# Local attention: softmax denominators from ScalarE row sums of the first scores, spread over the heads' rows by a bf16 matmul

### What does this kernel compute?

```python
HEADS, DIM_HEAD, WINDOW, QK_SCALE = 8, 64, 64, 8.0

def local_attention(q, k, v):            # blocks of 64; each looks at its own and the one before
    ...
    sim = jnp.einsum('bhwid,bhwjd->bhwij', bq, bk)
    mask = (i < j) | (i > j + WINDOW) | (j == -1)
    sim = jnp.where(mask, -jnp.finfo(sim.dtype).max, sim)
    attn = jax.nn.softmax(sim, axis=-1)
    out = jnp.einsum('bhwij,bhwjd->bhwid', attn, bv)

def _layer(x, wqkv, qs, ksc, wo, lg, lb, w1, b1, w2, b2):
    h = shift_token(x)
    q, k, v = jnp.split(h @ wqkv, 3, axis=-1)     # then split into heads
    q, k = rotary_xpos(l2norm(q) * qs, l2norm(k) * ksc)
    o = local_attention(q, k, v).transpose(0, 2, 1, 3).reshape(b, n, INNER)
    x = x + o @ wo
    ...                                            # shift, layer norm, gated GELU, w2
```

### Which lines change?

The tile of ones and the 128x256 reciprocals are gone. Instead, as soon as VectorE has a pair's row maxima, ScalarE takes exponents of the first scores, with the negated maximum as bias, and sums them along the row (`accum_out`); the exponents themselves are thrown away. VectorE inverts the 16 columns of sums and splits them into three bf16 parts as it does with the maxima. Two matmuls turn them into rows, ScalarE copies the rows to SBUF, eight bf16 matmuls with `sel3` spread each head's row over its 64 partitions in banks 2 and 3, and ScalarE copies that 128x1024 tile to SBUF. What is left for each pair is one multiplication. The banks of the first scores now come free only after both the maxima and the sums; the turns of all four engines are written anew (one line of each shown). In the other attention a wait on the maxima is added at the first exponents.

```diff
--- before.py
+++ after.py
@@ -78,31 +78,32 @@
...
-        "0010011010010011101001011101000010011111101000000111111010100100010001111110100000011111101001101001"
+        "0101010110000101110100101101000100011111101000000111111010100100100001111110100000011111101001101001"
...
@@ -297,6 +298,7 @@
         rstd = [sbuf(f"rstd{s}", [P, 16]) for s in S]
         negmax = [sbuf(f"negmax{s}", [P, TT, 8 * P], BF16) for s in S]
         spare = [sbuf(f"spare{s}", [P, TT, P], BF16) for s in S]
+        shares = [sbuf(f"shares{s}", [P, TT, P], BF16) for s in S]
         choice = [sbuf(f"choice{s}", [P, TT, P], BF16) for s in S]
         maxima = [sbuf(f"maxima{s}", [P, 64]) for s in S]
         minus_half = sbuf("minus_half", [P, 16])
@@ -686,6 +688,8 @@
                         act.activation(placed_to(s, 1, n, 0), placed(s, 1, 0), ACT.Identity,
                                        bias=w["ones_rows"][:, 0:1]).then_inc(*sig("q_copied", s).up())
                     elif stage == "unit":
+                        if n == 0:
+                            act.wait_ge(*sig("max_taken", s).next(act, 8))
                         act.wait_ge(*sig("st_ready", s).next(act))
                         if n >= 4 and n % 2 == 0:
                             act.wait_ge(*sig("pv_done", s).next(act))
@@ -980,7 +984,7 @@
 
 
 
-            return carve(s, 1024, 1024, TT * VL, 640, 640, 128, 16, 16, 1024, 258)
+            return carve(s, 1024, 1024, TT * VL, 640, 640, 128, 16, 16, 1024, 258, 128, 16, 640)
 
         def shift_scalar(act, step):
 
@@ -1029,6 +1033,7 @@
                         pe.wait_ge(*sig("v_copied", s).next(pe))
                     if pair >= 2:
                         pe.wait_ge(*sig("max_taken", s).next(pe))
+                        pe.wait_ge(*sig("sums_taken", s).next(pe))
                     at = pair * SEQ
                     both = [(bank(s, first + hh), slice(64 * hh, 64 * hh + 64)) for hh in range(2)]
                     for o, q0, k0, n in ((0, 0, 0, P), (P, P, 64, LOOK)):
@@ -1080,23 +1087,37 @@
 
                 pr = loc_probs(s, pair)
                 v = loc_buf(s)[2]
-                o = bank(s, 2 + pair % 2).rearrange("p (two q) -> p two q", two=2)
-                for part in range(2):
-                    for kt, q0, z, at in ((0, 0, LOOK, 0), (1, P, SEQ, LOOK)):
-                        for hh in range(2):
-                            va = kt * VL + (2 * pair + hh) * 64
-                            last = pe.matmul(o[64 * hh:64 * hh + 64, part, q0:z], v[:, va:va + 64] if part == 0 else ones_sq[:, 0:64],
-                                             pr[:, hh, at:at + z - q0], start=part == 0 and kt == 0, stop=part == 1 and kt == 1, skip_group_check=True)
+                o = bank(s, 2 + pair % 2, SEQ)
+                for kt, q0, z, at in ((0, 0, LOOK, 0), (1, P, SEQ, LOOK)):
+                    for hh in range(2):
+                        va = kt * VL + (2 * pair + hh) * 64
+                        last = pe.matmul(o[64 * hh:64 * hh + 64, q0:z], v[:, va:va + 64], pr[:, hh, at:at + z - q0],
+                                         start=kt == 0, stop=kt == 1, skip_group_check=True)
                 last.then_inc(*sig("o_ready", s).up())
 
             for s in (yield start + 36):
                 pe.wait_ge(*sig("k_copied", s).next(pe))
                 shift_scores(s, 0)
+            for s in (yield start + 36.5):
+                pe.wait_ge(*sig("max_split", s).next(pe))
+                for t in range(TT):
+                    last = pe.matmul(bank(s, 2, P, t * P), shares[s][:, t, :], w["identb"][:], start=True, stop=True)
+                last.then_inc(*sig("maxrow_ready", s).up())
+            for s in (yield start + 37.5):
+                pe.wait_ge(*sig("k_copied", s).next(pe))
+                rows_ = loc_buf(s)[10].bitcast(BF16)
+                for pair in range(4):
+                    for hh in range(2):
+                        last = pe.matmul(bank(s, 2 + pair // 2, SEQ, pair % 2 * SEQ)[64 * hh:64 * hh + 64],
+                                         w["sel3"][0:64, 2 * pair + hh, 0:64], rows_[0:64], start=True, stop=True)
+                last.then_inc(*sig("maxrow_ready", s).up())
             for pair in range(1, 4):
                 for s in (yield start + 36 + 3 * pair):
                     pe.wait_ge(*sig("exp_done", s).next(pe))
                     scores(s, pair)
                     shift_scores(s, pair)
+                    if pair == 1:
+                        pe.wait_ge(*sig("spread_copied", s).next(pe))
                     if pair == 3:
                         pe.wait_ge(*sig("heads_copied", s).next(pe))
                     weigh(s, pair - 1)
@@ -1143,7 +1164,7 @@
             yield from shift_scalar(act, start + 0.5)
             for t in range(TT):
                 for s in (yield start + 4.6 + 9 * t):
-                    qT, kT, v, a0, a1, rows_, rr, _, sq, _ = loc_buf(s)
+                    v, sq = loc_buf(s)[2], loc_buf(s)[8]
                     act.wait_ge(*sig("qkv_made", s).next(act))
                     act.activation(sq[:, 0:1024], psum[s][:, 0:1024], ACT.Square).then_inc(*sig("square_ready", s).up())
                     act.activation(v[:, t * VL:(t + 1) * VL], bank(s, 2), ACT.Identity).then_inc(*sig("v_copied", s).up())
@@ -1154,11 +1175,31 @@
                         act.wait_ge(*sig("qkT_ready", s).next(act))
                         dst = loc_buf(s)[part].rearrange("p (c n) -> p c n", c=4)[:, :, t * P:(t + 1) * P]
                         act.activation(dst, src, ACT.Identity).then_inc(*sig("q_copied" if part == 0 else "k_copied", s).up())
+            for pair in range(4):
+                first = 0 if pair % 2 == 0 else 2
+                for s in (yield start + 24.5 + 1.8 * pair):
+                    den, junk = loc_buf(s)[11], loc_buf(s)[12].bitcast(BF16)[:, pair % 2 * 640:(pair % 2 + 1) * 640]
+                    act.wait_ge(*sig("max_taken", s).next(act))
+                    for t, o, n in ((0, 0, P), (1, P, LOOK)):
+                        for hh in range(2):
+                            h = 2 * pair + hh
+                            last = act.activation(junk[:, o * 2 + hh * n:o * 2 + hh * n + n], bank(s, first + hh, n, o), ACT.Exp, bias=loc_max(s)[:, t, h:h + 1],
+                                                  accum_out=den[:, 8 * t + h:8 * t + h + 1])
+                    last.then_inc(*sig("sums_taken", s).up())
             for s in (yield start + 34.5):
                 act.wait_ge(*sig("maxrow_ready", s).next(act))
                 act.activation(loc_buf(s)[5].bitcast(BF16), bank(s, 3, SEQ), ACT.Identity)\
                    .then_inc(*sig("k_copied", s).up())
             for pair in range(4):
+                if pair == 1:
+                    for s in (yield start + 37):
+                        act.wait_ge(*sig("maxrow_ready", s).next(act))
+                        act.activation(loc_buf(s)[10].bitcast(BF16), bank(s, 2, SEQ), ACT.Identity)\
+                           .then_inc(*sig("k_copied", s).up())
+                    for s in (yield start + 38):
+                        act.wait_ge(*sig("maxrow_ready", s).next(act))
+                        act.activation(loc_buf(s)[8], psum[s][:, 2 * BANK:4 * BANK], ACT.Identity)\
+                           .then_inc(*sig("spread_copied", s).up())
                 for s in (yield start + 36 + 3 * pair):
                     act.wait_ge(*sig("st_ready", s).next(act))
                     act.activation(loc_probs(s, pair), psum[s][:, 0:2 * BANK].rearrange("p (h q) -> p h q", h=2)[:, :, 0:LOOK + P], ACT.Exp)\
@@ -1212,6 +1253,15 @@
                         dve.tensor_tensor(s3[:, :, 0:32], x3[:, :, 32:64], cs(1, 0, 32), ALU.mult)
                         dve_done(dve, dve.tensor_tensor(s3[:, :, 32:64], x3[:, :, 0:32], cs(1, 32, 64), ALU.mult))
                         dve.tensor_tensor(c3, c3, s3, ALU.add).then_inc(*sig("terms_ready", s).up())
+            def three_rows(s, src, tile):
+
+                rest = maxima[s][:, 32:48].rearrange("p (t n) -> p t n", t=TT)
+                twice = lambda a: a.unsqueeze(2).to_broadcast([P, TT, 2, 8])
+                d = [tile[s][:].rearrange("p t (two r) -> p t two r", two=2)[:, :, :, 8 * part:8 * part + 8] for part in range(3)]
+                dve_done(dve, dve.tensor_copy(d[0], twice(src)))
+                dve_done(dve, dve.tensor_tensor(rest, src, d[0][:, :, 0], ALU.subtract))
+                dve_done(dve, dve.tensor_copy(d[1], twice(rest)))
+                dve.tensor_tensor(d[2], twice(rest), d[1], ALU.subtract).then_inc(*sig("max_split", s).up())
             for pair in range(4):
                 first = 0 if pair % 2 == 0 else 2
                 for s in (yield start + 24 + 1.8 * pair):
@@ -1225,21 +1275,20 @@
                        .then_inc(*sig("max_taken", s).up())
             for s in (yield start + 31.5):
                 dve.wait_ge(*sig("max_taken", s).next(dve, 4))
```

(22 more changed lines are left out.)

### What does the profiler show before the change?

One profiled execution on the slowest core, in us unless ns is written; L12 is line 12 of the kernel. 1 busy time (PEld: TensorE's weight loads), 2 busy tenths in 40 slices (PEclk: granted clock), 3 DMA queues, 4 the chain that ended last, 5 costly groups with the idle time before them and its releaser, 6 DMA issues.

```text
span 8180.0 us, 100770 instructions
## 1 busy us (share of the span) xinstructions
PE 5450.8 (67%) x40706; PEld 3666.6 (45%) x40706; DVE 4941.3 (60%) x9904; ACT 2671.0 (33%) x4244; POOL 1667.0 (20%) x1806
## 2 busy tenths in 40 slices
PE   1678636786367863678636786367864688646886
PEld 0446424464244642456424564245542455424554
DVE  6663576635766457664576645766457654576545
ACT  0334313343133431334313343133431334313343
POOL 3220142201322014210142101421014210132101
PEclk7889768897688976889768898688886888768888
DMA  2000000000000000000000000000000000000000
GB/s 78 1 1 1 2 2 1 1 1 1 2 1 1 1 2 2 1 1 1 1 2 1 1 1 1 2 1 1 1 1 2 1 1 1 3 1 1 1 1 2
DMA packets 20226, 26.35 MB, mean 3 GB/s; under 512 B 4400, under 2 KB 16560, under 8 KB 19504
## 3 DMA queue, kind: packets, MB, share of 16 engines
q1 hardware_dynamic: 19760, 19.90, 0.7%
HBM read 17.80 MB, written 2.10 MB: 2 GB/s over the span
## 4 chain that ended last, share of the span: by engine, by line
PE 51%; DVE 32%; ACT 9%; POOL 4%; issue 3%; SPq 0%; DMA 0%; DVEq 0%; POOLq 0%; ACTq 0%
PE psum L1478 5%; PE psum L1009 5%; PE psum L422 5%; PE psum L1460 5%; PE psum L1088 3%; DVE maxima L899 3%; PE psum L802 3%; DVE arena L1241 3%; ACT arena L695 3%; PE psum L1052 2%; PE psum L404 2%; PE psum L826 2%; POOL rstd L382 2%; DVE arena L473 2%; PE psum L741 2%
## 5 line engine op out<-in xcount | busy, mean ns | idle before, releaser
L381 POOL TENSOR_SCALAR rstd<-mv 128x2 f32<-128x2 f32 (+3 forms) x496 | 99.0, 200 | 5560.3 <-DVE mv L368 3407.8
L404 PE MATMUL psum<-ident,tok 128*128 128x128 f32 x416 | 109.3, 354 | 922.0 <-DVE tok L511 521.0
L695 ACT ACTIVATE arena<-psum 128x1024 f32<-128x1024 f32 (+1 forms) x512 | 496.5, 970 | 423.1 <-PE psum L826 422.8
L899 DVE TENSOR_REDUCE maxima<-psum 128x4 f32<-128x1024 f32 (+1 forms) x512 | 572.4, 1149 | 63.0 <-PE psum L775 62.0
L1009 PE MATMUL psum<-L0f_wqkv,arena 128*128 128x512 f32 x768 | 456.0, 740 | 163.6 <-DVE arena L1214 136.2
L1241 DVE RECIPROCAL arena<-psum 128x256 f32<-128x256 f32 x256 | 449.1, 1754 | 141.2 <-PE psum L1088 137.6
L1460 PE MATMUL psum<-arena,L1f_w 128*128 128x256 f32 x2048 | 526.5, 381 | 0.0
L1478 PE MATMUL psum<-arena,L1f_w 128*128 128x256 f32 x2048 | 522.2, 379 | 0.0
L404 PEld LDWEIGHTS psum<-ident,tok 128*128 128x128 f32 x416 | 55.9, 171 | 1011.2 <-DVE tok L511 532.3
L382 POOL TENSOR_TENSOR rstd<-rstd,minus_half 128x2 f32<-128x2 f32 (+3 forms) x528 | 487.8, 924 | 44.2 <-POOL rstd L381 0.2
L1499 ACT ACTIVATE arena<-psum 128x512 f32<-128x512 f32 x512 | 305.5, 597 | 558.7 <-PE psum L1478 558.5
(11 more groups left out here) (374 smaller groups left out, 12679.2 us busy)
## 6 DMA issues: line engine op xcount, KB each, us to landing
L1f_w<-in_L1f_w SPq DMA_DIRECT2D x2, 2048.0 KB, 10.5
tok<-in_x SPq DMA_DIRECT2D x16, 128.0 KB, 2.2
out<-resid SPq DMA_DIRECT2D x16, 128.0 KB, 1.8
L0f_wqkv<-in_L0f_wqkv SPq DMA_DIRECT2D x2, 768.0 KB, 5.7
L3b_dec<-in_L3b_dec SPq DMA_DIRECT2D x1, 768.0 KB, 8.1
L0f_w<-in_L0f_w SPq DMA_DIRECT2D x2, 341.0 KB, 6.4
L0a_w<-in_L0a_w SPq DMA_DIRECT2D x2, 256.0 KB, 3.2
L0f_wo<-in_L0f_wo SPq DMA_DIRECT2D x2, 256.0 KB, 6.3
```

Of the source, the lines that this page charges most:

```text
L404: last = pe.transpose(psum[s][:, b * BANK + i * P:b * BANK + (i + 1) * P], src(s, i), w["ident"][:])
L695: act.activation(p, src, ACT.Exp, scale=a.scale).then_inc(*sig("exp_done", s).up())
L899: dve.tensor_reduce(maxima[s][:, at:at + 4].rearrange("p (i h) -> p h i", h=2), psum[s][:, first * BANK:(first + 2) * BANK].rearrange("p ( ...
```

### How fast was the old version?

| | |
|---|---|
| measured time, median of 3 runs | 8178.74 us (8174.94 to 8193.2) |
| the profiled execution's own time | 8181.92 us |
| its span | 8180.0 us |
| PE busy | 5450.8 us (67%), 40706 matmuls |
| DVE busy | 4941.3 us (60%), 9904 instructions |
| ACT busy | 2671.0 us (33%), 4244 instructions |
| POOL busy | 1667.0 us (20%) |
| granted TensorE clock, mean | 0.821 |

### Faster or slower?

The kernel now needs 1.4% more time.

The changed kernel takes 8301.92 us (8277.2 to 8304.63) against 8185.97 us for the one before in the same comparison: the ratio is 1.0139, with a 95% interval of 1.0124 to 1.0154. It is 1.4% slower; 8020 us, faster, was forecast.

The account below looks back on a forecast made before the run. No single engine was taken to bound local attention; its chain changes engines all the time. Removals of 348 us less 160 added gave 7990 us, taken as 8020 for other work behind, between 7910 and 8160.

Parts of the forecast that it names:

- the removed work: Local attention: multiplication by ones and big reciprocals gone, at most 348 us; forecast moved from 7990 to 8020 for work behind.
- the added work: Local attention's new steps, exponents with sums, small VectorE operations, matmuls and copies: 160 us left on the chain.
- Removed: at most 348 us.: Local attention's chain: 135 us for the multiplication by ones and 213 us for the reciprocals, together at most 348 us.
- Half of the weighing's share of the chain: The weighing lines hold 3.3% of the chain; the half that multiplies by ones goes, about 135 us.
- The reciprocals' 2.6% of the chain: 256 VectorE reciprocals of 1754 ns, 449 us of work; their share of the chain, counted as removed, is 213 us.
- the prediction's cut of 30 us: Some removed work will show other work behind it, so 8020 us was taken instead of 7990.
- 2.5 us a pass, 160 us, stay on the chain for the new steps.: New steps in each of 64 local attention passes, partly filled by the other sample's work: 2.5 us each left, 160 us.
- The strongest way to the other side: Dearer row sums, two more table loads and 3.5 us more waiting a pass: 390 us against 188, 8380 us; slower 0.10.

Follow-up runs that it names:

- the bare kernel: The kernel before without the multiplication by ones and the 256 reciprocals, nothing added: 8044.04 us in the old order of stages, 8226.89 us in the new.

### Why was the prediction wrong?

**The main cause.** What the change removes was worth only 150 us, and the new steps, with the order of stages that came with them, took 258 us. Without the multiplication by ones and the large reciprocals, and with nothing in their place, the kernel took 8044.04 us in the old order, against 8194.3 for the kernel before and 8301.92 for the changed one. Between the profiled executions of these two the span grew by 253 us, and all of it is TensorE's busy time, 5337.3 and 5590.0 us; its idle time is the same, 2706.8 and 2707.2. About 69 us are the 640 new matmuls. The other 184 are the old matmuls, which take longer at a lower mean granted clock, 0.820 in the bare kernel and 0.792 in the changed one.

**The new order is enough to bring the clock down.** The same kernel without ones, large reciprocals and new steps took 8226.89 us in the new order: 183 us more, more than the whole loss of 116. Its TensorE idle time is 2699.6 us, its busy time 5522.7, its clock 0.791. 158 of the 178 us between the two profiled executions lie in the local attention sublayers. As ratios to the kernel before, the removals alone bring it to 0.9821, the new turns to 1.0045, the new steps to 1.0139. But that split holds for this sequence only. With the new steps put in under the old order the kernel took 8423.35 us, 379 above the bare one, and from there the new order takes 121 us off. Shown is the sum of 258 us, and that the order alone costs 183 on the work that is left when the ones and reciprocals are out; what share of the 258 is due to the order in the changed kernel is not settled by these runs.

**The steps that failed** are two terms of the sum. The larger is the removed work: the prediction counted 348 us less 30 for other work behind it, and it was worth 150, 168 too few. The smaller is the added work: 160 us were counted, and it took 258, 98 too many; here the rewritten turns had no price at all. Had the removals paid the 318 us, the changed kernel would have come to some 8130 us, inside the range that was given (an estimate: 8301.92 less 168). A part of the order's price is in sublayers that the change does not otherwise touch: with the old turns put back there alone, the changed kernel took 8252.62 us, 49 less.

**"Removed: at most 348 us."** Half of the weighing's share of the chain, 135 us, gave 80 when it alone was taken out (8112.73 against 8192.55 us). The reciprocals' 2.6% of the chain, 213 us, gave 21 (8171.74 us), though VectorE lost 428 us of work. Both together gave 150, more than the 101 of the two alone, so each partly hid behind the other. The likely reason is that a link of the chain is worth only the distance to the next thing that would have held the same instruction; the prediction's cut of 30 us for that was far too small.

**"2.5 us a pass, 160 us, stay on the chain for the new steps."** In the new order the changed kernel is 75 us above the bare one; in the old order, with the new stages put in behind their predecessors, it is 379 above it. The 75 are close to the busy time of the new matmuls alone, 69 us: TensorE's busy time grew by 67 us and its idle time by 8. (There are two groups of new matmuls, 1.1 us a pass together, and not three.) The strongest way to the other side feared the row sums and two more table loads (the exchange of ScalarE's function table, 1283 ns each) in each pass. The sums cost 6.0 us of ScalarE a pass instead of 4.7, and were worth 12 us of the time when one small exponent for each pair stood in their place: TensorE waited for 32 us less, and at a lower clock it was busy for 27 us more. The table loads became fewer in all, 224 instead of 240. How the rest divides among the rows, the spreading and the waits was not measured. It was not shown that a better order for the new steps exists, and none of the runs of the whole change beat the kernel before.

**The clock.** The prediction left it out. A first theory, that fewer matmuls mean a lower clock, also fell: without the ones the clock stayed at 0.822, and with them put back into the changed kernel it was 0.788 and the time 140 us longer. With the same matmuls and the same idle time in all, another order of the two samples' stages moved it from 0.820 to 0.791, so what matters is where the idle time lies. In one place that was followed, between two groups of matmuls behind the thirteenth sublayer, the new order left TensorE idle for 3.0 us; the clock fell to 1.2 GHz in that gap, and a group of sixteen matmuls took 3.78 us instead of 2.00. In the old order a wait of 2.44 us near the same place left the clock at 2.4 GHz. The ten microseconds up to the fall had 6.1 us of TensorE work in the new order, 2.2 us of the gap included, and the ten around the place in the old one 6.8. How much of the 184 us comes about in this way was not measured.

The Trainium skill, page "TensorE: Matmul & The Clock Gate", section "HAM oscillation — how this bites in real kernels", describes waits between groups of matmuls in which the clock gate falls back, so that the next group starts at the lower rate; in its example the waits are for DMA. The trace agrees with that order of events, with the 3.78 us beside the 2.00, though here TensorE waited for VectorE.

### What carries over to other kernels?

When a change comes with a new order of an interleaved queue, price the order by itself: run the same instructions under both orders before any step of the work is judged, and compare TensorE's busy and idle time beside the granted clock. Equal idle and more busy time for the same matmuls means that the clock is the loss. Do it with the old work and with the new: here one and the same new order cost 183 us on the bare kernel and saved 121 on the changed one. And a line's share of the chain is no forecast of what its removal gives (here 21 us of 213, and 80 of 135); take it out alone before counting on it, and take out together what is to go together.

### What did the runs show of the hardware that was not expected?

The same 38658 matmuls took 5337.3 or 5522.7 us with 7 us between the idle times, under two orders of the same stages. The multiplications by ones put back into the changed kernel, 162 us more of TensorE's busy time (5751.9 against 5590.0), did not lift the clock (0.792 and 0.788). And an exponent of 128 columns with a row sum holds ScalarE for 370 ns, with a separate read of the accumulator of 214 ns behind it that overlaps it in part: such exponents start 0.34 to 0.40 us apart, read-outs included.
